# Issuing the value matmuls of each attention step one step later

## The diff under test

The index in PVAT at which a slot's value matmuls stand is raised by one, from n+1 to n+2, and for the first slot of a unit (a block and group) from n+2 to n+3. The release of the accumulators, the store of the output and the length of the token list follow from PVAT, so they also come one token later. Scores, tanh, mask and exponentials stay where they were.

```diff
             PVAT = [[] for _ in range(NS + 4)]
             for n, (u, kc) in enumerate(SLOT):
-                PVAT[n + 2 if kc == 0 else n + 1].append(n)
+                PVAT[n + 3 if kc == 0 else n + 2].append(n)
             NA = max(i for i, x in enumerate(PVAT) if x) + 1
```

## What the kernel has to compute

```python
x = x + attn(layernorm(x))
x = x + ffn(layernorm(x))
# attn, for q, k rotated and normalised per head
att = einsum('bhqd,bhkd->bhqk', q, k) / sqrt(128)
att = where(causal, att, -inf)
att = 50.0 * tanh(att / 50.0)
y = einsum('bhqk,bhkd->bhqd', softmax(att), v)
return y @ Wo.T + bo
# ffn: silu(x @ W_gate + lora) * (x @ W_up + lora) @ W_down + lora
```

## The kernel as it stood

| what | value |
|---|---|
| time, median of 3 runs (lowest to highest) | 3766.63 us (3761.7 to 3770.98) |
| profiled execution: time, span of its slowest core | 3781.06 us, 3779.5 us |
| busy: TensorE matmuls, weight loads | 3360.6 us (89%), 1639.4 us (43%) |
| busy: ScalarE, VectorE | 1610.0 us (43%), 1039.9 us (28%) |
| tanh of a slot (L1151), mean of 1,088 | 597 ns |
| exponential of a slot (L1161), mean of 1,088 | 622 ns |
| TensorE waiting for exponentials at L1249, whole span | 82.6 us in 127 waits |
| TensorE waiting for reloaded rows at L876, whole span | 69.1 us in 7 waits |
| granted clock, mean of the slowest core | 0.943 |

### Profiler output for the unedited kernel

One profiled execution on the slowest core, in us unless ns is written; L12 is line 12 of the kernel. 1 busy time (PEld: TensorE's weight loads), 2 busy tenths in 40 slices (PEclk: granted clock), 3 DMA queues, 4 the chain that ended last, 5 costly groups with the idle time before them and its releaser, 6 DMA issues.

```text
span 3779.5 us, 58910 instructions; the slowest of 8 cores (3747.8 to 3779.5 us)
## 1 busy us (share of the span) xinstructions
PE 3360.6 (89%) x18993; PEld 1639.4 (43%) x19348; DVE 1039.9 (28%) x2161; ACT 1610.0 (43%) x3401; POOL 292.7 (8%) x578
## 2 busy tenths in 40 slices
PE   1999996688999998968999999968899999999887
PEld 0444443344444444434444444434444444444333
DVE  0777874234222211023111110023321111110000
ACT  0755444756666665546666665546210000000000
POOL 0100000000111110000111111000000000000000
PEclk8999997589999999989999999989899999999998
DMA  9423213255666668764666667866654444444563
GB/s 175 136 74 82 77 53 76 70 118 124 117 112 117 117 110 140 131 154 109 114 110 116 110 118 124 146 146 153 126 110 75 80 72 82 72 74 81 110 118 90
DMA packets 119874, 408.06 MB, mean 108 GB/s; under 512 B 13728, under 2 KB 26528, under 8 KB 110624
## 3 DMA queue, kind: packets, MB, share of 16 engines
q0 software_dynamic: 68256, 264.02, 43.0%
q1 hardware_dynamic: 51328, 140.24, 12.5%
HBM read 617.86 MB, written 50.33 MB: 177 GB/s over the span
## 4 chain that ended last, share of the span: by engine, by line
PE 68%; DMA 6%; issue 3%; DVE 3%; ACT 2%; another core or an unknown queue 1%; SPq 0%; ACTq 0%; DVEq 0%; POOLq 0%
PE pb L955 31%; PE pb L988 14%; PE pb L1249 8%; PE pb L1233 5%; PE pb L889 5%; DMA xr<-x1d 2%; PE pb L960 2%; DMA out<-xr 2%; ACT qe L1161 2%; DMA hm<-yd 2%; DVE fst L761 1%; PE pb L970 1%; PE pb L925 1%; PE pb L1243 1%
## 5 line engine op out<-in xcount | busy, mean ns | idle before, releaser
L1151 ACT ACTIVATE qe<-pb 128x512 f32<-128x512 f32 x1088 | 649.5, 597 | 789.8 <-PE pb L1233 697.5
L955 PE MATMUL pb<-ln2f,ring 128*128 128x512 bf16 x4002 | 967.6, 379 | 6.9 <-issue 0.2
L1161 ACT ACTIVATE qe<-qe 128x512 bf16<-128x512 f32 x1088 | 676.5, 622 | 2.3 <-DVE qe L1182 2.3
L955 PEld LDWEIGHTS pb<-ln2f,ring 128*128 128x128 bf16 x4128 | 382.5, 98 | 379.9
L1249 PE MATMUL pb<-vt,qe 128*128 128x129 bf16 x4352 | 439.9, 229 | 114.0 <-ACT qe L1161 82.6
L1249 PEld LDWEIGHTS pb<-vt,qe 128*128 128x128 bf16 x4352 | 307.9, 101 | 449.8 <-issue 355.6
L1233 PE MATMUL pb<-qe,kf 128*128 128x512 bf16 x1026 | 411.7, 404 | 17.7 <-DVE vsb L1212 9.0
L988 PE MATMUL pb<-ring,hm 128*128 128x512 bf16 x1328 | 340.2, 386 | 24.7 <-DVE xr L845 21.8
L723 ACT ACTIVATE tg<-pb 128x512 f32<-128x512 f32 x172 | 101.9, 592 | 581.4 <-PE pb L960 581.4
L831 DVE SCALAR_TENSOR_TENSOR sg<-tg,pb 128x512 f32<-128x512 f32 x172 | 118.2, 687 | 840.4 <-ACT tg L723 840.4
L955 PE MATMUL pb<-hm,ring 128*128 128x512 bf16 x1376 | 311.0, 379 | 0.9 <-DVE wT L818 0.9
(11 more groups left out here) (124 smaller groups left out, 2665.1 us busy)
## 6 DMA issues: line engine op xcount, KB each, us to landing
ring<-wgu POOLq DMA_DIRECT2D x258, 544.0 KB, 6.0
ring<-wd POOLq DMA_DIRECT2D x132, 512.0 KB, 6.1
xb<-xp SPq DMA_DIRECT2D x32, 1024.0 KB, 6.5
ring<-wo POOLq DMA_DIRECT2D x64, 512.0 KB, 6.8
hm<-xp SPq DMA_DIRECT2D x16, 1024.0 KB, 12.9
x1d<-hm SPq DMA_DIRECT2D x16, 1024.0 KB, 11.0
xr<-x1d SPq DMA_DIRECT2D x64, 256.0 KB, 6.2
out<-xr SPq DMA_DIRECT2D x64, 256.0 KB, 7.0
```

What stands on the lines that cost most here:

```text
L955: t.matmul(pt.wide(pb[bank][:, 0:512]), w[:, c * 128:(c + 1) * 128], pt.rhs(c), start=(c == 0), stop=False)
L1151: a.activation(tsb[n % 3], pb[SBK[n % 2]][:, 0:512], ACT.Tanh, scale=SCALE_IN).then_inc(tnh, 1)
L1161: a.activation(esb[n % 6], tsb[n % 3], ACT.Exp, scale=50.0).then_inc(ex, 1)
```

## On the chip

Change in run time: -2.5%.

The kernel became faster: the ratio to the kernel before is 0.9748 (95% interval 0.9709 to 0.9787), which on the 3766.11 us of before is 3671 us. The plain median of the changed kernel's runs, 3883.08 us, is no measure of it, because it includes executions with a lower granted clock on one or both dies; the others took 3662.9, 3667.27 and 3683.63 us, the last of them the profiled one. The profiled executions of the slowest cores differ by 97.4 us (3779.5 and 3682.1 us).

What follows compares the result with a forecast made beforehand. TensorE was taken to bound the kernel where the change acts, ScalarE in the first 81 steps. 3766.6 us less 86 (woven stretch) and 8 (first steps) gave about 3673 us; predicted 3675 us, range 3650 to 3708.

Steps and rivals of the forecast that it cites:

- the short step that the prediction read: Trace before the change, 1401.15 to 1402.46 us: exponential ends at 1402.80, values' weight load starts at 1402.91 after 0.57 us idle.
- The loss per short step: Steps between 745 and 2580 us: values waiting for a late exponential lose 0.26 us, mostly invisible; the change removes it.
- The woven stretch: 745 to 2580 us, attention interleaved with projection and feed-forward matmuls: 86 us on the path to be gained.
- The 25 us of long waits: Weight loads ahead of the values: waits up to 7.8 us with ScalarE itself held up, not bridged by one step more.
- The first 81 steps: Start of attention: ScalarE is the limit and idles 9.8 us for scores behind waiting values; 8 us of it goes.
- The way to a slower kernel that was named: Waits only move to score banks or weight ring, later stores add 9 us, ending at 3776 us; slower 0.03.
- the seven waits for reloaded rows: Outputs stored one step later would lengthen each of these waits by 1.3 us, 9 us in all.
- Two rivals: Experiments' alternatives: gain from TensorE's order or later release and store; or from the first 81 steps and clock; no chances given.

## Afterwards

### Why the prediction was right

The main cause of the measured outcome: TensorE no longer waits for an exponential that finished late. Attention goes in slots, one chunk of keys against one block of queries each, and in the woven stretch its steps alternate with matmuls of projection and feed-forward. A step issues the scores two slots ahead and then value matmuls, and the exponential that these values needed stood on ScalarE behind the tanh of the scores that had been issued one step earlier. In the short step that the prediction read, 1.31 us from scores to scores with one block of woven matmuls between, this exponential ended 1.65 us after those earlier scores had started (1401.15 to 1402.80 us), and the values started 0.48 us after their step's scores instead of 0.22 us. On each of the eight cores 274 to 285 slots had such a step of 1.31 us before their values; 252 to 271 of them started at 0.45 to 0.51 us, and none at 0.22 us. With one step more of distance 0.22 us is the rule, and a woven slot takes 1.752 us instead of 1.850 us. Three kernels show that it is this wait: with the value matmuls left in place, but ScalarE's exponential put ahead of the tanh, the kernel took 0.9691 of the time (0.9612 to 0.9769) and a woven slot 1.748 us; with the delay given only to the 616 woven slots after which the step is short, 0.9741 and 1.758 us; with it given only to the other 379, after which two blocks of woven matmuls follow, 0.9958 (0.9924 to 0.9992) and 1.844 us.

- The forecast was 3675 us (3650 to 3708), the measurement 0.9748 x 3766.11 = 3671 us. The sum before rounding was 3673 us.
- The loss per short step, put at 0.26 us from two idle times of the weight load (0.57 less 0.31 us), was right. It was measured again as the difference of eight value matmuls with and without the wait, 0.88 less 0.62 us. But not each short step paid it: the wait stretched its own step to 1.57 us, and most values behind such a step (54 to 60 of 66 to 74 on each core) found their exponential ready. Some 270 losses of 0.26 us are 70 us; the rest of the woven gain lies in longer waits, which were not divided further.
- The woven stretch was to give 86 us: 273.2 us of idle weight loads, less 0.31 us in each of the 523 cases, which was taken to cost nothing, less 25 us for long waits. From the 81st slot to the last the kernel before took 1938.9 us and the changed one 1853.1 us, 85.8 us less, on the slowest cores of the two traces. On one and the same core it was 72.6 us on core 5 and 115.2 us on core 2, and 99 us in the mean of the eight cores, so the agreement to a microsecond is luck. The rows of the sum also ended at 2580 us, while the last slot came at 2677 us. A good part of what core 5 lacks is the clock in one change of stages, from slot 480 to 560: in the changed kernel this took 184.4 us on core 5 at a granted clock of 0.78 and 163.2 us on core 2 at 0.90. TensorE was busy for 152.4 and 130.6 us there, and its wait for reloaded rows was nearly the same (26.1 and 27.3 us).
- The 25 us of long waits were to stay, and they stayed under another name. Before the change they were waits of the values for an exponential (up to 7.8 us). After it the transposes of normalised rows have them, 24.5 us in 6 waits, where they had 0.2 us. All eight cores show it: waits of the values above 1 us, from 745 us on, fell from 24 to 27 us to at most 1.5 us, and the transposes' waits rose from at most 1.7 us to 24 to 27 us.
- The first 81 steps, the lone ones without woven matmuls, were to give 8 us; they took 100.6 instead of 107.5 us, 6.9 us less on the slowest cores, and 5.7 us less in the mean of the eight. The forecast took ScalarE to be the limit there and counted on its idle time for scores, which fell from 9.8 to 4.7 us. The 597 + 622 ns that it gave ScalarE per step are not exact; see the last section.
- The way to a slower kernel that was named, waits that only move to the score banks and later stores that lengthen the seven waits for reloaded rows by 9 us, didn't come. The waits for reloaded rows came to 65.3 us against 69.1. A new wait of scores for a tanh did appear, 25.9 us in 71 cases, but nearly two thirds of it (16.5 us) lie between 630 and 745 us, where ScalarE sets the pace.

Two rivals fell. If the gain came with the position of the value matmuls as such, or with the later release and store, moving 379 slots should have brought about a third of it, and putting only the exponential earlier none; they brought a sixth and all of it. If it started in the lone steps and the granted clock there, moving woven slots alone should have brought nearly nothing; it brought 88 of 99 us.

Open remains the small gain of the kernel with only the long steps moved, 0.42% with an interval that reaches down to 0.08%. Why delaying the values by two steps is no better (0.9745; 1.754 us per woven slot on five cores, 1.763 us on three) was not looked into.

### What to carry to other kernels

When an engine issues work in order behind another engine's result, compare start times and not idle times: here 0.26 us per late exponential hid behind a matmul that was listed as busy, and the visible waits in the woven stretch were 46.2 us where 86 us were to be had on the slowest cores. The distance between producer and consumer had to cover the short steps of an uneven weave (1.31 us) and not the mean (1.850 us); beyond that it gave nothing here (1.752 us per slot with one more step, 1.754 to 1.763 us with two). The same wait was removed on either side, by a later consumer (0.9748) or by an earlier place in the producer's order (0.9691).

### What the runs showed that was not expected

ScalarE's step is not the sum of its two durations. In the lone steps of the changed kernel (81 at the start of attention, without woven matmuls) it repeats every 1.20 us (timeline of the changed kernel):

```profile
689.92 0.60 ACT L1151 ACTIVATE qe<-pb 128x512 f32<-128x512 f32 x1
...
690.41 0.62 ACT L1161 ACTIVATE qe<-qe 128x512 bf16<-128x512 f32 x1
...
691.12 0.60 ACT L1151 ACTIVATE qe<-pb 128x512 f32<-128x512 f32 x1
```

With the exponential put ahead of the tanh it repeats every 1.00 us (timeline of that kernel):

```profile
720.41 0.62 ACT L1161 ACTIVATE qe<-qe 128x512 bf16<-128x512 f32 x1
720.94 0.58 ACT L1151 ACTIVATE qe<-pb 128x512 f32<-128x512 f32 x1
721.41 0.62 ACT L1161 ACTIVATE qe<-qe 128x512 bf16<-128x512 f32 x1
```

Neighbouring activations overlap: the next starts 0.47 to 0.53 us after one that is listed for 0.58 to 0.62 us. The Trainium skill (ScalarE: Activation LUTs, section "What ACT_TABLE_LOAD costs") has back-to-back activations overlap by about 93 ns, which agrees with the 0.09 us between 0.62 us listed and 0.53 us to the next start. Only the tanh behind an exponential in the changed kernel starts 0.71 us later. By the code it writes the tanh buffer that just this exponential reads (three buffers, n % 3) and so waits for its end, while in the other order that buffer was read one exponential earlier. The times fit this, but no run changed the number of buffers. Over the lone steps the kernel with the exponential ahead took 92.8 us against 100.6 us; 80 times 0.20 us would be 16 us, so not each step gained it.

The granted clock of TensorE in the lone steps moved with the change. From 680 to 745 us, the rows of the kernel before and then of the one after (stretch, length, busy time of PE, PEld, DVE, ACT and POOL with their instructions, granted clock, DMA share, GB/s):

```profile
680.00:745.00 65.00, 50.27 (x260) 24.89 (x264) 15.25 (x40) 56.01 (x101) 0.00 (x0) 0.53 0.16 35
```

```profile
680.00:745.00 65.00, 43.39 (x247) 21.04 (x246) 14.72 (x37) 53.70 (x97) 0.00 (x0) 0.71 0.35 112
```

Before, this was nearly always the lower level of 1.2 GHz; after, it is a mixture of the two levels. (The window holds the first woven slots of the changed kernel, whose lone steps end at 730 us; up to 728 us the clock is 0.54 and 0.78.) It is not what made the woven stretch faster: there the clock from 800 to 1300 us is 0.99 in both kernels, and with only the woven slots of short steps moved the lone steps took 105.8 us, at 0.51 from 680 to 745 us, and 88 of the 99 us of woven gain were there. How much of the 6.9 us of the lone steps themselves belongs to the clock, no run separates.
